# Two layers in one program: the last stage in other buffers, positions in the statistics table, rotations in parts, a ring of four, mask gathers two steps apart

## What was changed

- Last stage: the buffers of `zx`, `zs`, `wo`, `ot`, `sgt`, `at` lie elsewhere. Rows of x are gathered earlier (three of four for `zx` after the last gelu, one after the first half of the last product; those for `x1` during the last attention pairs). `wo` is loaded by SyncE at the end of the last product, `ot[0]` without waiting for the scatters `dZS`; `ot[1]` and the gate and base loads still come after them. VectorE's and ScalarE's last parts are distributed differently over 18 steps instead of 17.
- Positions: a contiguous load at the start, a column of the statistics table that is gathered anyway, a transpose and four writes, instead of four gathers and one strided write.
- Rotations (`rope`): only the cast out of PSUM is done in the turn; the four other operations follow in parts at the start of later steps (`rest_part`, `rest_all`).
- The ring of exponentials `pt` has 4 instead of 6 buffers.
- Mask gathers: the four of a part wait for ScalarE's exponentials, two steps apart.

```diff
--- before.py
+++ after.py
@@ -28,7 +28,7 @@
 NU = NP * NQB
 NS = NU * NKC
 HEAD = NBLK - 4
-RING = 6
+RING = 4
 PROJ_PACE = 6
 PROJ_AHEAD = 3
 VW = 66
@@ -197,16 +197,16 @@
 POS_STEP = 13
 ACT_LAG = 4
 MASK_STEPS = 30
-FINAL_STEPS = 17
+FINAL_STEPS = 18
 BASES = 2 * NQT
 BASE_FIRST, BASE_PACE = 6, 26
 THR = 32
 ROUNDS = 7
 ROUND_STEPS = 6
-NCONST = 11
+NCONST = 12
 SEMS = (
     "a_bt a_c a_ex a_fex a_h a_ht a_own a_r a_r1 a_rm a_sin a_th a_zt dA0 dA1 dA2 dA3 dBS dBX "
-    "dC dL1 dL2 dM1 dMK dMT dO0 dO1 dO2 dO3 dOT0 dOT1 dPB dPC dPO dPS dPW dRB dRW dSG0 dSG1 dST dSTW dTB dUA "
+    "dC dL1 dL2 dM1 dMK dMT dO0 dO1 dO2 dO3 dOT0 dOT1 dPB dPC dPS dPW dRB dRW dSG0 dSG1 dST dSTW dTB dUA "
     "dUB dUK0 dUK1 dW10 dW11 dW12 dW13 dW20 dW21 dWD dWO dWS0 dWS1 dX0 dX1 dX2 dX3 dX4 "
     "dX5 dXB dXS0 dXS1 dY0 dY1 dY2 dY3 dZS dZX0 dZX1 dZX2 dZX3 g_nb g_own g_vt p_av p_c p_oh p_sc p_tp p_turn "
     "p_vb v_b v_b2 v_bs v_dig v_fl v_g v_gw v_hn v_idx v_mt v_mv v_nh v_oh v_own v_pos v_pr "
@@ -224,7 +224,7 @@
 
     x_in = ein("x", [S, D])
     m_in = ein("m", [8 * S, S // 8])
-    pos_in = ein("pos", [S, 1], I32)
+    pos_in = ein("pos", [128, NT], I32)
     wdq_t = ein("wdq_t", [D, C]); wdkv_t = ein("wdkv_t", [D, C])
     wuq_t = ein("wuq_t", [C, D]); wuk_t = ein("wuk_t", [C, D]); wuv_t = ein("wuv_t", [C, D])
     wo_t = ein("wo_t", [D, D])
@@ -256,11 +256,11 @@
     vt = sb("vt", [128, 2, NKC, 2 * VW], BF16)
     qt = sb("qt", [128, 2, SQ], BF16)
     pt = sb("pt", [128, RING, 1024], BF16)
+    fr = sb("fr", [128, 2, 512], F32)
     r_q = sb("r_q", [128, 512], BF16)
     r_s = sb("r_s", [128, 512], BF16)
-    bt = sb("bt", [128, 512], F32)
-    bd = sb("bd", [128, 512], F32)
-    bx = sb("bx", [128, 512], F32)
+    bb = sb("bb", [128, 1536], F32)
+    bt, bd, bx = bb[:, 0:512], bb[:, 512:1024], bb[:, 1024:1536]
     dinv = sb("dinv", [128, 2, 8], F32)
     oq = sb("oq", [128, 2, 4, 128], BF16)
     ots = sb("ots", [128, 4, 512], BF16)
@@ -304,8 +304,9 @@
     padc = sb("padc", [128, 1], F32)
     selc = sb("selc", [128, 4], I32)
     selh = sb("selh", [128, 32], I32)
-    posc = sb("posc", [128, 4], I32)
-    posf = sb("posf", [128, 4], F32)
+    posi = sb("posi", [128, NT], I32)
+    posf = sb("posf", [128, 32], F32)
+    posr = sb("posr", [128, 32], F32)
     stc = sb("stc", [128, 4, 8], F32)
     rm = sb("rm", [128, 4, 3], F32)
     fv = sb("fv", [128, 4, 16, VW], BF16)
@@ -366,14 +367,14 @@
     w2s = [fb(16 + 36 * j, 8 * 512).rearrange("p (c o) -> p c o", c=8) for j in range(2)]
     gh = [ff(24, 512), ff(60, 512)]
     gu = [ff(26, 512), ff(62, 512)]
-    zx = [ff(28 + 4 * k, D) for k in range(4)]
-    zs = [ff(44 + 4 * k, D) for k in range(4)]
+    zx = [ff(20 + 4 * k, D) for k in range(4)]
+    zs = [bb[:, 0:1024], ff(59, D)]
     zt = ff(16, D)
 
-    wo = fb(0, NP * D).rearrange("p (c o) -> p c o", c=NP)
-    ot = [fb(16 + 8 * j, 7 * 512).rearrange("p (c t) -> p c t", c=7) for j in range(2)]
-    sgt = [ff(32 + 4 * j, D) for j in range(2)]
-    at = [ff(40 + 4 * j, D) for j in range(4)]
+    wo = fb(36, NP * D).rearrange("p (c o) -> p c o", c=NP)
+    ot = [fb(k, 7 * 512).rearrange("p (c t) -> p c t", c=7) for k in (52, 20)]
+    sgt = [ff(4 * j, D) for j in range(2)]
+    at = [ff(k, D) for k in (8, 12, 16, 28)]
 
     e10, e5, e11 = small[:, 3:4], small[:, 4:5], small[:, 5:6]
     pcol1, invb, sgnb = small[:, 0:1], small[:, 1:2], small[:, 2:3]
@@ -819,22 +820,41 @@
         def own():
             e.wait_ge(*c.last)
 
+        rest = [None]
+
         def rope(cos, sin, dst, rt=None, ru=None):
+            rest_all()
             b = turn()
             if not ropes[0]:
                 e.wait_ge(sem["dTB"], 32)
             if ropes[0]:
                 e.wait_ge(sem["v_rope"], ropes[0])
             e.tensor_copy(r_q, b).then_inc(*t.up(sem["v_turn"]))
-            e.wait_ge(sem["v_turn"], t.k)
+            ropes[0] += 1
+            rt, ru = (dst, r_s) if rt is None else (rt, ru)
+            rest[0] = turned(t.k, cos, sin, dst, rt, ru)
+
+        def turned(copied, cos, sin, dst, rt, ru):
+
+            e.wait_ge(sem["v_turn"], copied)
             e.stream_shuffle(r_s.bitcast(I32), r_q.bitcast(I32), SHUF).then_inc(*c.up(sem["v_own"]))
-            rt, ru = (dst, r_s) if rt is None else (rt, ru)
             e.tensor_tensor(rt, r_q, cos, ALU.mult).then_inc(*c.up(sem["v_own"]))
-            own()
+            shuffled = c.last
+            yield
+            e.wait_ge(*shuffled)
             e.tensor_tensor(ru, r_s, sin, ALU.mult).then_inc(*c.up(sem["v_own"]))
-            own()
+            rotated = c.last
+            yield
+            e.wait_ge(*rotated)
             e.tensor_tensor(dst, rt, ru, ALU.add).then_inc(sem["v_rope"], 1)
-            ropes[0] += 1
+
+        def rest_part():
+            if rest[0] is not None and next(rest[0], "end") == "end":
+                rest[0] = None
+
+        def rest_all():
+            while rest[0] is not None:
+                rest_part()
 
         def k_turn(p, tb):
             yield False
@@ -1052,8 +1072,10 @@
 
             for n in range(GATHER_STEPS):
                 if n == POS_STEP:
-                    e.wait_ge(sem["dPO"], 16 * 4)
-                    e.tensor_copy(posf, posc).then_inc(sem["v_pos"], 1)
+                    e.wait_ge(sem["dST"], 16 * 4)
+                    e.tensor_copy(posf[:, 0:4], stc[:, :, 5]).then_inc(*c.up(sem["v_own"]))
+                    own()
+                    e.transpose(posr, posf).then_inc(sem["v_pos"], 1)
                     AT["pos"] = side.now
                 yield None
             for k in range(4):
@@ -1131,22 +1153,20 @@
                 if fp + j == 0:
                     e.wait_ge(sem["v_tab"], 1)
                     e.wait_ge(sem["dMT"], 16 * 32)
-                if fp:
-                    e.wait_ge(sem["a_fex"], 4 * (fp - 1) + 1 + j)
-                rope(fcos, fsin, (fq if j == 0 else fk)[fp % 2], ms[j][:, 0:512], ms[j][:, 512:1024])
+                rope(fcos, fsin, (fq if j == 0 else fk)[fp % 2], fr[:, 0, :], fr[:, 1, :])
                 AT["f"] = side.now
                 yield True
 
             def sc(fp, kc):
                 n = 4 * fp + kc
                 for h in range(2):
+                    if kc + h == 0:
+                        rest_all()
                     b = turn()
                     if n == 0:
                         e.wait_ge(sem["dMK"], 16 * 4)
                     if n >= 2:
                         e.wait_ge(sem["a_fex"], n - 1)
-                    if h == 0:
-                        e.wait_ge(sem["v_rope"], ropes[0])
                     e.scalar_tensor_tensor(ms[n % 2][:, h * 512:(h + 1) * 512], b, 0.125, mask[:, kc, :], ALU.mult, ALU.add).then_inc(*t.up(sem["v_turn"]))
                     yield True
 
@@ -1264,9 +1284,10 @@
                         yield True
 
             e.wait_ge(sem["v_turn"], t.k)
+            AT["w2"] = side.now
             for k in range(4):
                 e.tensor_scalar(x1[:, k, :], x1[:, k, :], stc[:, k, 0:1], None, ALU.mult).then_inc(*c.up(sem["v_own"]))
-            for _ in range(6):
+            for _ in range(2):
                 yield None
             for k in range(4):
                 e.wait_ge(sem[f"dZX{k}"], 16)
@@ -1282,17 +1303,20 @@
                 yield None
             for k in range(4):
                 e.wait_ge(sem["a_zt"], k + 1)
-                e.scalar_tensor_tensor(zs[k], zs[k], 1.0, x1[:, k, :], ALU.add, ALU.mult).then_inc(*c.up(sem["v_own"]))
-                own()
+                e.scalar_tensor_tensor(x1[:, k, :], zs[k % 2], 1.0, x1[:, k, :], ALU.add, ALU.mult).then_inc(*c.up(sem["v_own"]))
                 e.tensor_scalar(zt, zx[k], stc[:, k, 1:2], stc[:, k, 2:3], ALU.subtract, ALU.mult).then_inc(*c.up(sem["v_own"]))
-                e.tensor_scalar(zs[k], zs[k], 0.5, None, ALU.mult).then_inc(*c.up(sem["v_own"]))
-                own()
-                e.tensor_tensor(zt, zt, zs[k], ALU.mult).then_inc(*c.up(sem["v_own"]))
+                own()
+                e.tensor_scalar(x1[:, k, :], x1[:, k, :], 0.5, None, ALU.mult).then_inc(*c.up(sem["v_own"]))
+                own()
+                e.tensor_tensor(zt, zt, x1[:, k, :], ALU.mult).then_inc(*c.up(sem["v_own"]))
                 own()
                 e.tensor_tensor(zx[k], zx[k], zt, ALU.add).then_inc(sem["v_z"], 1)
                 if k < 3:
                     e.wait_ge(sem["v_z"], k + 1)
                 yield None
+                if k == 1:
+                    for _ in range(5):
+                        yield None
 
         def mask_rows(n):
 
@@ -1345,7 +1369,9 @@
                 e.scalar_tensor_tensor(nmh, mv[:, :, 0], -1.0, r1h, ALU.mult, ALU.mult).then_inc(sem["v_nh"], 1)
                 e.wait_ge(sem["v_wa"], 1)
                 e.wait_ge(sem["a_h"], NT)
-                e.memset(statt[:, :, 4:8], 0.0).then_inc(*c.up(sem["v_own"]))
+                e.memset(statt[:, :, 6:8], 0.0).then_inc(*c.up(sem["v_own"]))
```

(69 more changed lines are left out.)

## The program it belongs to

```python
def rope(t, pos): ...            # rotate halves by pos * inv_freq
def attn(x):                     # 16 heads of 64
    h = layernorm(x); c_q = h @ w_down_q.T; c_kv = h @ w_down_kv.T
    q = rope_pairs(c_q @ w_up_q.T); k = rope_pairs(c_kv @ w_up_k.T); v = c_kv @ w_up_v.T
    return softmax(q @ k.T / 8) @ v @ w_out.T + x
def ffn_ref(x):                  # only 511 routed rows of 4096 are processed
    weights = x @ router_w + router_b
    kc = int(0.125 * 4096) - 1
    sel_idx = sort(topk(weights, kc + 1)[:kc]); sel_mask = weights > thr
    x_sel, pos_sel, w_sel = x[sel_idx], position_ids[sel_idx], weights[sel_idx]
    m_sel = attention_mask[sel_idx][:, sel_idx]
    hn = rmsnorm(x_sel) * ln1
    a = softmax(rope(hn @ wq, pos_sel) @ rope(hn @ wk, pos_sel).T / 8 + m_sel)
    x1 = x_sel + a @ (hn @ wv) @ wo
    x2 = x1 + gelu(rmsnorm(x1) * ln2 @ w1) @ w2
    return zeros.at[sel_idx].set(x2 * w_sel) + x * (1 - sel_mask)
xn = layernorm(x); s = attn(xn); g = silu(ffn_ref(xn)); x = x + s * g     # x: (4, 4096, 1024)
```

## The kernel as it stood

| | us |
|---|---|
| median of 3 runs | 1595.73 (1590.65 to 1599.38) |
| the profiled execution's own time | 1602.86 |
| its span, slowest core (3) | 1601.0 |
| spans of the eight cores | 1553.7 to 1601.0 |
| TensorE busy | 1294.0 (81%) |
| ScalarE busy | 1205.3 (75%) |
| VectorE busy | 874.7 (55%) |
| GpSimd busy | 159.8 (10%) |
| chain that ended last | PE 52%, DVE 21%, issue 10%, ACT 8%, DMA 5% |

### One profiled run, no edit

The page is one execution under the profiler, slowest core; times in us unless marked ns, Lnnn a source line. Parts: engine busy times, 40 slices in busy tenths (PEclk is TensorE's granted clock), DMA queues, the critical chain, the costliest instruction groups (busy, mean ns, idle before and its releaser), DMA issues.

```text
span 1601.0 us, 39710 instructions; the slowest of 8 cores (1553.7 to 1601.0 us)
## 1 busy us (share of the span) xinstructions
PE 1294.0 (81%) x14115; PEld 723.7 (45%) x14115; DVE 874.7 (55%) x1853; ACT 1205.3 (75%) x1316; POOL 159.8 (10%) x184
## 2 busy tenths in 40 slices
PE   0787787866575778899788888999999999974997
PEld 0444344533253534455445554465455445532553
DVE  2678478645633346666566356726645655362334
ACT  1677777856563777789778788899898889982982
POOL 2011000031223300000000200001001000021000
PEclk9999998987687878889999999999999999976999
DMA  9533611127475823223421653426254252016567
GB/s 202 157 103 105 99 27 35 47 27 122 115 154 109 175 50 48 47 37 51 78 60 45 117 90 51 73 59 90 57 95 58 45 90 25 5 57 204 177 199 249
DMA packets 145835, 145.35 MB, mean 91 GB/s; under 512 B 74731, under 2 KB 116715, under 8 KB 145232
## 3 DMA queue, kind: packets, MB, share of 16 engines
q0 software_dynamic: 78048, 51.02, 23.0%
q1 hardware_dynamic: 65536, 88.75, 18.6%
q10 hardware_dynamic: 2064, 3.05, 0.6%
HBM read 136.76 MB, written 46.79 MB: 115 GB/s over the span
## 4 chain that ended last, share of the span: by engine, by line
PE 52%; DVE 21%; issue 10%; ACT 8%; DMA 5%; another core or an unknown queue 2%; DVEq 1%; ACTq 1%; POOL 1%; SPq 0%; POOLq 0%
PE PS L790 14%; ACT pt L1554 6%; PE PA L805 6%; PE PB L805 5%; PE PG L698 4%; PE PG L484 3%; PE PG L448 3%; PE PG L427 3%; DVE r_q L828 3%; PE PG L683 3%; PE PG L592 2%; DVE r_s L830 2%; PE PS L744 2%; DVE r_s L834 2%
## 5 line engine op out<-in xcount | busy, mean ns | idle before, releaser
L1554 ACT ACTIVATE pt<-PS 128x1024 bf16<-128x1024 f32 x1024 | 1017.3, 1025 | 282.8 <-PE PS L790 183.6
L790 PE MATMUL PS<-qt,kt 64*128 64x512 bf16 x2048 | 423.1, 408 | 86.6 <-ACT pt L1554 74.3
L805 PEld LDWEIGHTS PA<-vt,pt 128*128 128x128 bf16 x4096 | 249.0, 101 | 238.3 <-issue 112.5
L805 PE MATMUL PA<-vt,pt 128*128 128x65 bf16 x4096 | 305.5, 198 | 31.5 <-DVE oq L881 31.4
L805 PE MATMUL PB<-vt,pt 128*128 128x65 bf16 x4096 | 303.2, 198 | 4.9 <-issue 4.4
L805 PEld LDWEIGHTS PB<-vt,pt 128*128 128x128 bf16 x4096 | 203.9, 100 | 6.0 <-issue 3.9
L790 PEld LDWEIGHTS PS<-qt,kt 64*128 64x128 bf16 x2048 | 102.7, 93 | 161.7 <-issue 110.7
L828 DVE CAST r_q<-PG 128x512 bf16<-128x512 f32 x112 | 77.1, 689 | 153.2 <-PE PG L427 71.3
L427 PE MATMUL PG<-ckv,wk 128*128 128x512 bf16 x256 | 81.8, 405 | 6.4 <-DVE FA L1150 3.6
L484 PE MATMUL PG<-FA 128*128 128x512 bf16 x224 | 68.3, 396 | 20.4 <-DMA FA<-o_scr 15.9
L448 PE MATMUL PG<-wv,ckv 128*128 128x128 bf16 x1024 | 83.1, 228 | 1.4 <-issue 1.4
(11 more groups left out here) (237 smaller groups left out, 1506.0 us busy)
## 6 DMA issues: line engine op xcount, KB each, us to landing
FA<-x SPq DMA_DIRECT2D x32, 512.0 KB, 3.8
bx<-x SPq DMA_DIRECT2D x32, 256.0 KB
sg_scr<-bt SPq DMA_DIRECT2D x32, 256.0 KB
a_scr<-bx SPq DMA_DIRECT2D x32, 256.0 KB
mt_scr<-FA SPq DMA_DIRECT2D x32, 256.0 KB
FA<-fw POOLq DMA_DIRECT2D x32, 256.0 KB, 4.7
FA<-fw POOLq DMA_DIRECT2D x8, 1024.0 KB, 9.4
FA<-sg_scr SPq DMA_DIRECT2D x16, 512.0 KB, 4.8
```

The source lines that it names most:

```text
L790: m = e.matmul(sb_[:, h * 512:(h + 1) * 512], kt[64 * h:64 * h + 64, p % 2, kc * 128:(kc + 1) * 128], qt[64 * h:64 * h + 64, p % 2, qb * 5 ...
L805: m = e.matmul((PA, PB)[h][:, c * 128:c * 128 + 65], pt[:, i % RING, h * 512 + c * 128:h * 512 + (c + 1) * 128], vt[:, p % 2, kc, h * VW:h ...
L1554: e.activation(pt[:, i % RING, :], s_bank(i), AF.Exp, scale=0.125).then_inc(sem["a_ex"], 1)
```

## Timing with the edit

The changed kernel takes 1529.95 us (1526.43 to 1530.11); the kernel before took 1597.56 us beside it. In some executions of these kernels the cores of one die are granted a lower clock and take longer; the times here are taken from the others.

A forecast was written before the change was run, and what follows sets the result against it. The prediction took TensorE to bound the last stage, starved just before by the scatter chain. 18 us from the last stage, 8 from positions and 0 from the rest made -26 us, 1595.7 to 1570 us, range 1552 to 1588.

The forecast's parts named there:

- the last stage: End of the kernel: loading wo and ot[0] before the scatters are done gains 18 us of about 33 lost.
- the positions: Around 350 us: the statistics table removes four position gathers and makes the write contiguous, gaining 8 us of ScalarE's 19.3 us standstill.
- rotations in parts: Rotations: doing them in parts moves VectorE's work to later steps and removes none; no row prices it, 0.
- 33 lost ones: From 1400 to 1480 us: 43 exponentials, worth 46 us, fill 80 us, so about 33 us are lost.
- two things that would remain: Last stage: VectorE's last two chunks lag behind the steps, then scatters, ot[1] and gate loads; about 15 us kept.
- The ring of four: Exponentials' buffers: exponential i already follows values i-4 in TensorE's order, so four buffers change nothing, 0.
- the paced gathers: Mask gathers two steps (2.2 us) apart: 0, with the weights queued slightly later.
- The feared way to the slower side: Paced gathers delay mask rows and value weights, VectorE blocks, 31 us lost; time about 1610 us; chance of slower 0.06.

## Review

### Why the prediction was wrong

The prediction was 1570 us (range 1552 to 1588), as the sum of 18 us from the last stage, 8 us from the positions, and nothing from the other parts. The kernel took 1529.95 us. The direction was right, and about 40 us were missed. The stretches below are those between the starts of two of the 1024 exponentials, as medians of the eight cores.

**The main cause: rotations in parts.** The prediction said that this part moves VectorE's work to later steps and removes none, and priced it at 0. With the rotations done whole again and everything else as changed, the kernel took 1562.88 us instead of 1529.95; the loss sits in steps 240 to 480 (318.8 against 295.5 us; 327.8 in the kernel before) and 512 to 912 (473.2 against 461.2 us). So the spread rotations gave 33 us of the kernel's 67.6 us (35.3 us by the steps), about half. The step that failed is the inference from "no work removed" to "no time gained". VectorE is busy for only 55% of the span, but what counted was when it reads a bank: TensorE's side turns have only two PSUM banks, and VectorE empties them in program order. In the kernel before, a rotation held VectorE for about 3.8 us (586.61 to 590.42 us), during which both banks filled; TensorE then stood still for 2.58 us, with the attention steps behind it in the same order, and ScalarE for 3.50 us. With a bank read between the parts the interval between the two exponentials there fell from 4.5 to 1.5 us. When the four operations were deferred by one step but kept together, the kernel took 1555.5 us, and steps 240 to 480 still took 316.9 us: it is the spread that counts there, not the deferral. In steps 512 to 912 that kernel took 466.5 us, so there the deferral alone gave 6.7 of the 12.0 us.

The kernel before had signs of this: the chain that ended last gives VectorE 21% of the span, with the rotation's lines as VectorE's largest (3, 2 and 2%), and in steps 240 to 480 ScalarE on the slowest core waited 56.3 us for TensorE's scores (26.1 us after). The prediction used the chain only for the last stage.

**A smaller part of that gain is TensorE's clock.** In steps 240 to 480 the granted clock, as the median of the eight cores, was 0.93 in the kernel before, 0.95 with rotations whole and 0.97 after. The slowest cores (3, 7 and 5) differ more, 0.90, 0.94 and 0.97:

```profile
573.00:908.00 335.00, 279.70 (x3254) 156.51 (x3253) 201.32 (x435) 269.21 (x283) 21.59 (x24) 0.90 0.31 58
```

```profile
547.00:869.00 322.00, 271.32 (x3252) 151.77 (x3248) 199.88 (x434) 268.39 (x283) 21.66 (x24) 0.94 0.32 60
```

```profile
556.00:852.00 296.00, 261.70 (x3251) 148.82 (x3250) 195.24 (x435) 266.34 (x283) 21.66 (x24) 0.97 0.37 65
```

The columns are length, then busy time (instructions) of PE, PEld, DVE, ACT and POOL, granted clock, DMA share and GB/s. The same matmuls took 279.7, 271.3 and 261.7 us on these cores, and 273.0, 266.0 and 261.3 us in the median. In the kernel before, the granted clock was 1.00 in the 6 us that end with most of the 2.58 us of idleness, and 0.57 right behind it, so mostly the lower level of 1.2 GHz (it had been low, 0.72, in the 12 us ahead of these rows too):

```profile
585.00:591.00 6.00, 3.78 (x46) 1.84 (x44) 3.58 (x7) 4.93 (x6) 0.00 (x0) 1.00 0.24 76
591.00:595.00 4.00, 3.64 (x25) 1.76 (x26) 0.81 (x2) 1.49 (x2) 0.00 (x0) 0.57 0.00 0
```

The Trainium skill, page "TensorE: Matmul & The Clock Gate", section "Part 1: The HAM clock gate", says that the array's clock has two states, and that idleness puts it to 1.2 GHz and sustained activity to 2.4 GHz. By that rule the stalls are paid twice, once as waiting and once as slow matmuls behind them; this trace agrees, with 0.57 behind the idle stretch and 1.00 ahead of it. No run separates clock from waiting, but an estimate follows from the medians: between rotations whole and the changed kernel TensorE's busy time fell by 4.7 us (266.0 to 261.3) and the stretch by 23.3 us, so most of the gain there is waiting that went away.

**The last stage: right in mechanism, and nearly in size.** The prediction took 18 us out of 33 lost ones, because the first block of heads no longer waits for the scatters. With the old last stage and all else changed, steps 912 to 944 took 69.4 us instead of 51.3, 18 us, and the kernel 1547.3 us, 17 us more. TensorE's wait for the first block of heads, 18.5 us in that kernel, is gone. The prediction named two things that would remain, VectorE's last parts, which lag behind the steps, and then the scatters and the loads behind them. The first is the larger: in the 40 us in which VectorE works through those parts (33.1 us busy) TensorE is busy for only 23.5 us. VectorE's wait for gates and bases behind the scatters, 12.8 us, stops TensorE for only 2.7 us.

**The positions: about right in their stretch, and not visible in the time.** The prediction took 8 us, as less than half of the 19.3 us in which ScalarE stood still without a named releaser while positions were gathered. On the slowest cores these stops shrank from 19.3 to 12.5 us, by 6.8. VectorE's wait beside them did not go: it was 7.3 us for the gathered positions and is 7.1 us for the gathered statistics. Steps 112 to 144 took 50.1 us before, 49.2 with only the rotations' temporaries and the ring changed, and 47.6 with positions and the gathers of x1 as before in the changed kernel; in the five kernels with the table they took 40.6 to 43.2 us. That is 4 to 10 us. But the changed kernel with positions and x1 gathers as before took 1521.76 and 1528.23 us, no more than the changed kernel, so the time of the slowest core does not bear it out.

**The ring of four and the paced gathers: 0, as forecast.** The shorter ring, with own temporaries and without the wait for the exponential, alone on the kernel before took 1593.9 us (ratio 1.0032 [0.998, 1.0084]). With the gathers issued at once instead of two steps apart the changed kernel took 1516.32 and 1525.63 us, and every stretch of steps stayed as it was within the cores' spread. The feared way to the slower side, VectorE blocked by late mask parts, did not occur.

**What is left.** A term that the prediction did not have: the gathers for x1, spread instead of in a burst, gave 5.0 us in steps 464 to 480 (18.1 against 23.1 us). By the steps, which together fell by 70 us, 35 are then from the rotations, 16 to 18 from the last stage, 5 from the x1 gathers, and some 11 sit in steps 112 to 240, of which the positions account for 4 to 10.

### What to carry to other kernels

Where several engines walk through one program order with two buffers between them, ask of each long group of instructions on the emptying engine not how busy that engine is, but what the buffers' producer does meanwhile: where the group lasts longer than the two turns that fill both buffers, the producer stops, and all that follows in its order (here 3.8 us against turns 0.9 us apart). Such a group can be cut so that the buffer is read between its parts; over the two stretches where it mattered here, moving it as a whole to another place gave 8.6 of 35.3 us, cutting it gave the other 26.7. When no row prices a part that reorders work, look at the timeline of one place where it acts before writing 0.

### What the runs showed of the hardware

Small stops can cost more than their length: a TensorE idle for 2.58 us was granted 0.57 of its clock in the next 4 us, and over 240 steps the median granted clock was 0.95 with rotations whole and 0.97 with them spread, with 266.0 and 261.3 us for the same matmuls.

Around the first gathers ScalarE stopped with a releaser that the profile calls remote, 19.3 us before and 12.5 us after on the slowest cores, while GpSimd issued gathers one after another. The stops come by die (cores 0 to 3, cores 4 to 7): in each of the five kernels with positions in the statistics table, the four cores of one die had none in steps 112 to 144 and took 35.0 to 37.8 us, and the four of the other stopped for 5.5 to 13.4 us and took 44.8 to 52.1. With the four position gathers 23 of 24 cores stopped. What they waited for was not found.
